# Layer 2's attention branches: three stages, or one stage of 48 steps

### What is the reference?

```python
def _L2_attn_ref(x, wq, wk, wv, wgq, wgk, wgv, r_out_w, gate_local_w, gate_remote_w, w_out):
    ...
    local = _local_window_attn(Q, K, V)      # per block of 32: softmax(Q Kw / sqrt(8) + mask) Vw
    GQ = (x @ wgq)...
    GK = _pool_to_latents(x @ wgk)...        # mean over chunks of the sequence, 64 latents
    GV = _pool_to_latents(x @ wgv)...
    lsc = jnp.einsum('bhsd,bhnd->bhsn', GQ, GK) / np.sqrt(LAT_HD).astype(np.float32)
    lsc = jnp.where(lmask[None, None], lsc, -jnp.inf)
    lp = jax.nn.softmax(lsc, axis=-1)
    rem = jnp.einsum('bhsn,bhnd->bhsd', lp, GV)
    rem = rem.transpose(0, 2, 1, 3).reshape(Bx, Sx, LATENT_DIM) @ r_out_w
    ...
    gl = jax.nn.sigmoid(jnp.einsum('bhsd,hd->bhs', Q, gate_local_w))[..., None]
    gr = jax.nn.sigmoid(jnp.einsum('bhsd,hd->bhs', Q, gate_remote_w))[..., None]
    out = gl * local + gr * rem
    out = out.transpose(0, 2, 1, 3).reshape(Bx, Sx, D_MODEL)
    return out @ w_out
```

### Which lines change?

The three stages become one. q and k are projected into all eight PSUM banks; the masked copies of k are cut from PSUM by ScalarE (chunks 1 and 3) and VectorE (0 and 2), with no unmasked copy of k in SBUF. The padded copy of x goes too: windows are copied from the normed x. The latent keys and values are built before the first step, the latent mask by GpSimd in steps 4 to 8. The 32 local and 16 latent steps run as one sequence of 48. Fronts run three steps ahead, a step's output products come one step after its transposes, and the latent output copy moves from VectorE to ScalarE. Score tiles remain four deep, PSUM pairs two deep.

```diff
-def l2_window(nc, m, inp, r):
+def l2_branches(nc, m, r, w, gate_w):
     STEPS = TOK // (2 * WIN)
+    ALL = STEPS + NT
+    AHEAD = 3
...
+    KCHUNKS = ((0, 2), (1, 3))
+    ORDER = (("k", 0), ("k", 1), ("q", 0), ("k", 2), ("k", 3), ("q", 1), ("q", 2), ("q", 3))
...
+        ps = own.enter_context(psum(nc, "branches", [P, 8, CH]))
+        vps, sps, tps, ops = (ps[:, 2 * i:2 * i + 2, :] for i in range(4))
+        proj = {unit: ps[:, (4, 5, 6, 7, 1, 3, 0, 2)[i], :] for i, unit in enumerate(ORDER)}
...
# gpsimd
+                for s in range(AHEAD):
+                    prepare(s)
+                pool.memset(gk[:], 0.0).then_inc(blocks_zeroed, 1)
+                pool.memset(gv[:], 0.0).then_inc(blocks_zeroed, 1)
+                for s in range(ALL):
+                    k = s % 4
                     pool.wait_ge(maxed, s + 1)
                     pool.tensor_tensor(x[:, k], x[:, k], st[:, k, 0, :]..., ALU.subtract)
                         .then_inc(less_max, 1)
+                    if s + AHEAD < STEPS:
+                        prepare(s + AHEAD)
+                    if 4 <= s < 9:
+                        latent_blocks(s, s - 4)
...
# tensor
+                for unit in ORDER:
+                    kind, c = unit
+                    pe.matmul(proj[unit], w[:, 0 if kind == "q" else 1, :], m.xn[:, cs(c)], start=True, stop=True)\
+                      .then_inc(q_raw if kind == "q" else k_raw, 1)
+                pe.wait_ge(k_cut_act, 4)
+                pe.wait_ge(pooled, 3)
+                pe.matmul(cps[0:LD, 0:NL], r.wg[:, 2, :], pm[:], start=True, stop=True)
+                pe.matmul(cps[:, NL:NL + LD], pool2[:].rearrange("p a n -> p (a n)"), r.wg[:, 3, :], start=True, stop=True)\
+                  .then_inc(kv_raw, 1)
+                pe.wait_ge(q_ready, 2)
+                pe.wait_ge(q_ready_act, 2)
+                pe.wait_ge(k_cut, 8)
+                pe.wait_ge(k_cut_act, 8)
+                pe.wait_ge(padded, 2)
...
+                def turn(s):
+                    k, par = s % 4, s % 2
                     pe.wait_ge(p_ready, s + 1)
+                    if s >= 2:
                         pe.wait_ge(pt_ready, s - 1)
-                        pe.wait_ge(local_ready, (s - 1) * 4)
...
+                def weigh(s):
+                    k, par = s % 4, s % 2
                     pe.wait_ge(pt_ready, s + 1)
+                    if s == 1:
+                        pe.wait_ge(blocks, 9)
+                    if s >= 2:
+                        pe.wait_ge(out_ready, outs_before(s - 1))
...
-                def body(s, k):
-                    if not isinstance(s, int) or s + 2 < STEPS:
-                        front(s + 2, k % 2)
-                    back(s, k)
+                for s in range(AHEAD):
+                    front(s)
+                for s in range(ALL):
+                    if s + AHEAD < ALL:
+                        front(s + AHEAD)
+                    if STEPS <= s + AHEAD + 1 < ALL:
+                        latent_query(s + AHEAD + 1 - STEPS)
+                    turn(s)
+                    if s:
+                        weigh(s - 1)
+                weigh(ALL - 1)
# scalar
+                def cut(c):
+                    act.wait_ge(k_raw, raw_count(("k", c)))
+                    for g in range(4):
+                        act.activation(kg[:, g, WIN + c * CH:WIN + (c + 1) * CH], proj["k", c], ACT.Copy, scale=m.hmod[:, g:g + 1])\
+                           .then_inc(k_cut_act, 1)
...
+                cut(KCHUNKS[1][0])
+                copy_q(0)
+                cut(KCHUNKS[1][1])
+                copy_q(2)
...
+                for s in range(ALL):
+                    par = s % 2
+                    if s + 1 < ALL:
+                        exp(s + 1)
                     act.wait_ge(turned, s + 1)
+                    if s >= 2:
                         act.wait_ge(out_raw, s - 1)
                     act.activation(pt[:, par].rearrange("p a n -> p (a n)"), tps[:, par, :], ACT.Copy).then_inc(pt_ready, 1)
+                    if s >= 2:
+                        pick(s - 2)
+                    if s + AHEAD < STEPS:
+                        values(s + AHEAD)
+                    if STEPS <= s + AHEAD + 1 < ALL:
+                        latent_query(s + AHEAD + 1 - STEPS)
...
# vector
+                dve.tensor_reduce(pm[:], m.xn[:].rearrange("p (n c) -> p n c", c=CHUNK), AX.X, ALU.add).then_inc(pooled, 1)
...
+                cut(KCHUNKS[0][0])
+                dve.wait_ge(pooled, 1)
+                dve.tensor_scalar(pm[:], pm[:], 1.0 / CHUNK, None, ALU.mult).then_inc(pooled, 1)
+                dve.wait_ge(pooled, 2)
+                dve.tensor_copy(pool2[:], pm[:].unsqueeze(1).to_broadcast([P, 2, NL])).then_inc(pooled, 1)
+                cut(KCHUNKS[0][1])
+                copy_q(1)
+                copy_q(3)
                 dve.wait_ge(masks_set, 12)
...
+                for s in range(AHEAD):
+                    front(s)
                 dve.wait_ge(kv_raw, 1)
+                dve.wait_ge(blocks_zeroed, 2)
                 dve.tensor_tensor(gk[0:LD], cps[0:LD, 0:NL]..., ALU.mult).then_inc(blocks, 1)
                 for i in range(4):
                     for half in range(2):
...
                         dve.tensor_copy(gv[rows, i, HD * h:HD * h + HD], cps[rows, NL + HD * h:NL + HD * h + HD])
                            .then_inc(blocks, 1)
+                for s in range(ALL):
+                    middle(s)
+                    if s + AHEAD < ALL:
+                        front(s + AHEAD)
+                    if s < 2:
+                        dve.tensor_scalar(gate_w[:, s, :], m.head_ones[:], ...)
```

More of the change, by code:

```diff
@@ L1929, in l2_window @@
[L1929 to L1950, removed]
+        pm, pool2 = sb("pooled_mean", [P, NL]), sb("pooled", [P, 2, NL])
@@ new lines, in l2_branches, with at, tile @@
+        gk, gv = sb("latent_keys", [P, LH, NL]), sb("latent_values", [P, 4, P])
+        gq = sb("latent_q", [P, 2, P])
+        ps = own.enter_context(psum(nc, "branches", [P, 8, CH]))
+        vps, sps, tps, ops = (ps[:, 2 * i:2 * i + 2, :] for i in range(4))
+        proj = {unit: ps[:, (4, 5, 6, 7, 1, 3, 0, 2)[i], :] for i, unit in enumerate(ORDER)}
+        cps = proj["k", 1]
+        with stage(nc, "gates", "q_raw", "k_raw", "q_ready", "q_ready_act", "k_cut", "k_cut_act", "padded", "masks_set", "v_zeroed",
+                   "mask_set", "pooled", "kv_raw", "blocks_zeroed", "blocks", "q_masked", "x_copied", "v_raw", "lq_raw", "lq_ready",
+                   "scored", "v_masked", "shifted", "maxed", "less_max", "exped", "totaled", "inverted", "p_ready", "turned",
+                   "pt_ready", "out_raw", "out_ready") as (
+                block, gates, q_raw, k_raw, q_ready, q_ready_act, k_cut, k_cut_act, padded, masks_set, v_zeroed,
+                mask_set, pooled, kv_raw, blocks_zeroed, blocks, q_masked, x_copied, v_raw, lq_raw, lq_ready,
+                scored, v_masked, shifted, maxed, less_max, exped, totaled, inverted, p_ready, turned,
+                pt_ready, out_raw, out_ready):
+            raw_count = lambda unit: [u for u in ORDER if u[0] == unit[0]].index(unit) + 1
+            def at(t, s):
+                return t[:, s * KW:s * KW + KW]
+            def tile(t, n):
+                return t[:, n * P:(n + 1) * P]
@@ L1977, in _, with prepare @@
                 pool.memset(mask0[:, 0, 0:WIN], NEG).then_inc(masks_set, 1)
-                def prepare(s, par):
-                    if not before(s, 2):
+                pool.memset(vm[:], 0.0).then_inc(v_zeroed, 1)
+                def prepare(s):
+                    par = s % 2
+                    if s >= 2:
                         pool.wait_ge(scored, s - 1)
                         pool.wait_ge(v_raw, s - 1)
-                    if before(s, 1):
-                        pool.wait_ge(padded, 3)
-                    pool.tensor_tensor(qm[:, par], at(r.q, s, 0).rearrange("p (b i) -> p b i", b=2).unsqueeze(2)
+                    for b in range(2):
+                        first = s * KW + (b - 1) * WIN
+                        if first < 0:
+                            pool.tensor_copy(xw[:, par, b, :, WIN:KW], m.xn[:, 0:WIN].unsqueeze(1).to_broadcast([P, 2, WIN]))\
+                                .then_inc(x_copied, 1)
+                        else:
+                            pool.tensor_copy(xw[:, par, b], m.xn[:, first:first + KW].unsqueeze(1).to_broadcast([P, 2, KW]))\
+                                .then_inc(x_copied, 1)
+                    if s < 2:
+                        pool.wait_ge(q_ready_act, 1)
+                    elif s == TOK // NCH // KW:
+                        pool.wait_ge(q_ready_act, 2)
+                        pool.wait_ge(q_ready, 2)
+                    pool.tensor_tensor(qm[:, par], at(r.q, s).rearrange("p (b i) -> p b i", b=2).unsqueeze(2)
                                        .to_broadcast([P, 2, 4, WIN]),
@@ L1988, in prepare, with latent_blocks @@
```

(127 more changed lines are left out.)

258 lines of the change are left out of this document (37 added, 221 removed).

### What did one profiled run look like?

One profiled execution on the slowest core, in us unless ns is written; L12 is line 12 of the kernel. 1 busy time (PEld: TensorE's weight loads), 2 busy tenths in 40 slices (PEclk: granted clock), 3 DMA queues, 4 the chain that ended last, 5 costly groups with the idle time before them and its releaser, 6 DMA issues. The chain is left out here.

```text
span 2064.4 us, 30821 instructions
## 1 busy us (share of the span) xinstructions
PE 1729.7 (84%) x10655; PEld 1118.2 (54%) x10655; DVE 1427.2 (69%) x2106; ACT 1198.2 (58%) x2024; POOL 1132.3 (55%) x1023
## 2 busy tenths in 40 slices
PE   6647999999578587676888999899999999999988
PEld 3314777789443366443553555555555555555564
DVE  3656777763255588665238888888888888888883
ACT  4373333336246376234347877778787777777860
POOL 1234455523200466211334788888888888888881
PEclk8678999997689899897999999999999999999999
DMA  3102222221000000002213999989989899999983
GB/s 76 29 27 84 73 82 82 78 67 32 24 14 0 13 1 1 0 1 81 76 45 66 164 165 158 157 153 159 159 163 161 156 164 164 161 161 158 165 159 61
DMA packets 632550, 193.08 MB, mean 94 GB/s; under 512 B 591601, under 2 KB 624130, under 8 KB 632398
## 3 DMA queue, kind: packets, MB, share of 16 engines
q1 hardware_dynamic: 624006, 167.56, 44.9%
q0 software_dynamic: 8224, 23.51, 3.7%
q10 hardware_dynamic: 168, 0.06, 0.0%
HBM read 36.90 MB, written 12.48 MB: 24 GB/s over the span
## 5 line engine op out<-in xcount | busy, mean ns | idle before, releaser
L2966 DVE TENSOR_REDUCE half_max<-scores 128x1 f32<-128x1024 f32 x512 | 614.8, 1219 | 134.3 <-PE scores L2748 129.0
L2665 POOL TENSOR_TENSOR p_low<-p,p_high 128x2048 f16<-128x2048 f32 (+15 forms) x256 | 576.1, 2250 | 153.2 <-ACT p_high L2892 130.3
L2748 PE MATMUL scores<-k_high,q_pair 128*128 128x512 f16 x1024 | 303.7, 378 | 68.6 <-ACT p L2877 63.9
L2877 ACT ACTIVATE p<-scores,exp_bias 128x1024 f32<-128x1024 f32 (+7 forms) x384 | 317.4, 861 | 68.5 <-DVE exp_bias L2971 66.0
L2892 ACT ACTIVATE p_high<-p 128x2048 f16<-128x2048 f32 (+15 forms) x256 | 282.6, 1104 | 43.5 <-DMA pT_high<-p_high 33.2
L2748 PE MATMUL scores<-k_low,q_pair 128*128 128x512 f16 x1024 | 304.2, 379 | 0.0
L2768 PEld LDWEIGHTS scores<-v_pair,pT_high 128*128 128x128 f16 x2176 | 149.4, 98 | 104.1 <-issue 59.2
L2768 PE MATMUL scores<-v_pair,pT_low 128*128 128x129 f16 x2176 | 183.8, 220 | 9.9 <-DMA pT_low<-p_low 9.3
L2768 PE MATMUL scores<-v_pair,pT_high 128*128 128x129 f16 x2176 | 186.4, 220 | 3.5 <-DMA pT_high<-p_high 3.2
L2768 PEld LDWEIGHTS scores<-v_pair,pT_low 128*128 128x128 f16 x2176 | 145.1, 98 | 44.9 <-DMA pT_low<-p_low 13.8
L2748 PEld LDWEIGHTS scores<-k_low,q_pair 128*128 128x128 f16 x1024 | 99.2, 97 | 121.7
(11 more groups left out here) (499 smaller groups left out, 3257.2 us busy)
## 6 DMA issues: line engine op xcount, KB each, us to landing
pT_high<-p_high SPq DMA_TRANSPOSE x256, 3.6
pT_low<-p_low SPq DMA_TRANSPOSE x256, 3.7
slots<-zero_row SPq DMA_DIRECT2D x1, 3036.0 KB, 14.1
slot_rows<-slots SPq DMA_DIRECT2D x23, 132.0 KB, 2.4
slots_out<-expert_out SPq DMA_DIRECT2D x23, 128.0 KB, 1.8
w_up<-in_L_ffn_inter_w_dram SPq DMA_DIRECT2D x1, 2048.0 KB, 9.1
x_tokens<-in_L_attn_x_dram SPq DMA_DIRECT2D x4, 256.0 KB, 3.4
dispatched<-moe_rows SPq DMA_DIRECT2D x1, 1024.0 KB, 11.5
```

What stands on the lines that cost most here:

```text
L2665: pool.tensor_tensor(flat(pl[:, buf, b0:b0 + n, :]), flat(p32[:, buf, b0:b0 + n, :]), flat(ph[:, buf, b0:b0 + n, :]), ALU.subtract).then_i ...
L2748: mm = pe.matmul(ps[:, b.start + i, :], q, k[:, par, cs(2 * half + i)], start=start, stop=not start)
L2877: act.activation(flat(p32[:, buf, b0 + first:b0 + first + w, :]), flat(ps[:, banks(p, half), :])[:, 0:w * P], ACT.Exp, bias=bias[:, p:p + ...
L2966: dve.tensor_reduce(mx[:, p % 2, half:half + 1], flat(ps[:, b[half], :]), AX.X, ALU.max, negate=True)\
```

### What were the times without the change?

| what | value |
|---|---|
| time, median of 3 runs | 2067.01 us (2066.27 to 2069.74) |
| profiled execution: its time, its span | 2066.19 us, 2064.4 us |
| busy share of the span: PE, DVE, ACT, POOL | 84%, 69%, 58%, 55% |
| mean granted TensorE clock | 0.933 of full speed |
| layer 2's attention, first q product to last latent output copy | 683.6 to 909.3 us of the span |

### What did the forecast say?

No engine was full: three stages ran one behind another, and joined steps would be bound by nearly level TensorE and VectorE. Gains 12 + 10 + 15 - 2 + 4 + 12 = 51 us gave 2016 us, range 2007 to 2031.

### Faster or slower?

The kernel now needs 2.3% less time.

| | before | after |
|---|---|---|
| time, median | 2068.38 us | 2022.38 us |
| ratio to the kernel before | | 0.977 (95% interval 0.9747 to 0.9793) |
| profiled execution: its time, its span | 2066.19, 2064.4 us | 2017.0, 2015.2 us |
| first projection product (q before, k after) to first gate product | 226.8 us | 178.3 us |
| the rest of the span | 1837.6 us | 1836.9 us |

The changed kernel is 46.0 us faster by the medians. Its executions took 2017.0, 2022.36 and 2022.39 us; a fourth took 4186.78 us, twice the others, is left out of the ratio, and its cause stays open.

A forecast was written before the change was run, and what follows sets the result against it.

The forecast's parts named there:

- the latent keys and values built among them: Their blocks, about 2 us of VectorE work, stay on the path and are subtracted from the gain.
- a drain and a refill: Branches take 3 and 6 us beyond their steps; one drain and one refill go, taking back 4 us.
- The start: Ahead of first scores: keys cut straight from PSUM by two engines while GpSimd makes masks, about 12 us less.
- The wait for ScalarE's copy: TensorE's 0.69 us wait per step in both branches is filled by the previous step's output products.
- The local step: Local branch: 3.60 us falls to 3.22, TensorE 2.91 and VectorE 2.98 nearly level; 32 x 0.38 = 12 us.
- The latent step: Latent branch: 3.82 us falls to 3.2, TensorE 3.13 and VectorE 3.08; 16 x 0.62 = 10 us.
- The break: The 15 us between local and latent branches goes entirely.
- The way to a slower kernel: Shared banks and four score buffers chain the engines: 4.5 us a step, about 2075 us; slower given 0.02.
- The smaller gain from GpSimd's mask work: GpSimd's latent mask work within five local steps reduces the gain; called more likely than a slower kernel, no size given.

### Why the prediction held in its sum, and where its steps missed

The attention took 48.5 us less in the trace (whole kernel: 2068.4 to 2022.4 us, 46.0 less, ratio 0.977). The main cause is twofold, and each half was shown alone. Joining three stages into one, with steps in their old order, made the attention 31.0 us shorter: its start fell from 25.7 to 11.4 us and the 15 us between the branches vanished. Putting the output products one step behind the transposes, with the three stages kept, made it 29.0 us shorter: TensorE no longer stands still for 0.69 us a step while ScalarE copies the transposed weights. Both together reach 48.5 and not 60.0 us, mainly because the change also moved one small copy on ScalarE to a bad place. With that copy alone put back, the attention took 8.0 us less; with a look-ahead of two steps in place of three, 2.2 us less. If these two add up, 1.3 us stay open.

The terms, by the distance of VectorE's first operations, and what had been forecast:

| part | before | after | difference | forecast |
|---|---|---|---|---|
| first projection product to first local scores on VectorE | 25.7 | 11.4 | -14.3 | -12 |
| local steps 2 to 32 | 107.9 | 96.2 | -11.7 | -10 (-12 for the steps, +2 for the latent keys and values built among them) |
| latent steps 1 to 16 | 57.9 | 52.6 | -5.3 | -10 |
| all between and behind | 35.3 | 18.1 | -17.2 | -19 (-15 for the break, -4 for a drain and a refill) |
| sum | 226.8 | 178.3 | -48.5 | -51 |

That the sum came within 2.5 us is in part luck: the latent steps and the break gave 4.7 and 1.8 us less than forecast, the start and the local steps 2.3 and 1.7 more.

- **The start**, forecast 12 us shorter because keys are cut from PSUM by two engines while GpSimd builds the masks, and because VectorE and GpSimd had worked largely one after the other before: 14.3 us, but that reading of the kernel before was wrong. There VectorE's four masked copies of k (8.3 us, from 693.9 us on) lay beside GpSimd's preparations (12.4 us, from 693.9 to 706.3), and it was GpSimd that TensorE waited for. By the two traces most of the gain is that GpSimd begins 10 us earlier, with the projections. It also has less to do, as the padded copy of x is gone (its copy alone took 2.85 us), and its small operations are quicker: setting the 128x64 mask to zero took 0.15 us for 1.23. The cut of the keys by two engines matters for where the new start ends, since VectorE now ends last. No run took these parts of the start one by one.
- **The wait for ScalarE's copy** as the thing that the later output products fill: right. With them put back behind the same step's transposes, and all else as in the change, the 0.69 us returned, the step was 3.60 us again, and the attention took 20.4 us more. The look-ahead of three steps has no part in it: with two, the attention took 2.2 us less.
- **The local step**, put at 3.22 us since TensorE and VectorE were thought to hold each other up at nearly level loads: the size was right (3.21) by luck, its make-up was not. The steady step is 3.06 us, which is VectorE's five operations back to back (0.69 + 0.69 + 0.68 + 0.20 + 0.81 = 3.07); no hand-over cost shows. The difference to the mean of 3.21 is 4.5 us over 30 steps, and what was put among the steps answers for nearly all of it: 2.2 us of VectorE for building the latent keys and values, forecast as 2 in a term of its own, and 2.1 us for the four selects of the latent mask.
- **The latent step**, put at 3.2 us: this is the step that failed most. It measured 3.50, and the term gave 5.3 us for the 10 forecast. The prediction took TensorE's 3.82 us less its wait of 0.69 and saw no new wait. But the change copies the next latent query on ScalarE behind its wait for the transposes, the copy of the transposes and the output copy, where the kernel before had it ahead of them. ScalarE works in program order, so the query comes late, TensorE's score product waits for it (7.0 us over 15 steps), and VectorE for the scores (7.8 us). With this copy alone moved ahead of the wait, the latent step took 3.08 us and the attention 8.0 us less, 170.3 us. In three stages with the new order, where the copy had its old place, the latent step was 3.01 us. In one stage with the old order the late copy cost nothing that shows (3.82 us, as before), since TensorE was busy with the output products while ScalarE made it.
- **The break** and one drain and refill, forecast at 19 us: 17.2. The third step of look-ahead lengthened the end, from the last latent scores to the first gate product: 12.2 us, and 9.8 with two steps.
- **The way to a slower kernel**, shared banks and four score buffers tying the engines into one chain of 4.5 us a step: it did not come about. Behind the first three, no local step took over 3.82 us and no latent step over 4.11; in the steady local steps the only waits left on TensorE are for VectorE. The forecast's own figure for this case does not come out of its terms: 216 us for 200 and a start 12 us shorter make 2071 us, not 2075.
- **The smaller gain from GpSimd's mask work**, named as a risk: real, at 2.1 us. With the four selects left out the local steps took 94.1 us for 96.2.

### What carries over to other kernels?

Where an engine in the middle of a step only waits for a copy of what it has just made, give it the step before's consumers of that copy: that one reordering took 3.60 us steps to 3.07, and more look-ahead in its place did nothing. When moving work between positions in an in-order engine's program, check for each small copy who waits for it: 0.27 us of ScalarE, placed behind a wait, cost 0.4 us in each of 16 steps. And read a stage boundary by the stretch from the last full step to the next one: the break here held 7.4 us of VectorE's work in 15 us, and joining the stages gave more than its length, since the start of the first stage shrank as well: there GpSimd's 12.4 us of preparations had waited for a meeting of all engines, though masks, zeros and windows of x need nothing from the stage before it.

### What did the runs show of the hardware?

- VectorE's product of two SBUF tensors and a GpSimd operation slow each other. Alone (GpSimd idle, latent branch before) the 128x512 product took 0.69 us; started 0.25 us before the end of GpSimd's subtraction, 0.80; started 0.04 us behind a 1.14 us select of 32x1024 it took 1.63. It thus ended 0.53 us after the select did, about when it would have if held up for nearly all of the select. GpSimd's subtraction, started 0.45 us before that product ended, took 1.35 us instead of 1.04. VectorE's reductions, with one SBUF input, kept their 0.68 us in the same steps. The Trainium skill, "SBUF — State Buffer", section "SBUF: two separate sides", states that of a VectorE instruction with two SBUF inputs and a GpSimd instruction that reads SBUF, the one that starts first has the ports they share for its whole length, and that the other fully blocks. The trace agrees in kind. Where a full block would make 0.69 + 1.10 = 1.79 us the product took 1.63, where it would make 1.04 + 0.45 = 1.49 us the subtraction took 1.35, and where it would make 0.69 + 0.25 = 0.94 us the product took 0.80. So here 0.14 to 0.16 us of the second operation was overlapped each time.
- Around a stage boundary TensorE's granted clock was low. In the 15 us break before, with TensorE busy for 4.8 us, its mean was 0.62 of full speed, so a good part of it at the lower of the two levels (1.2 of 2.4 GHz); in the break of the kernel with only the steps reordered it was 0.53. The first 25.7 us had 0.70. In the joined stage the start had 0.85 and the latent branch 1.00 (0.93 before). What the clock was worth can be read in two places. From the first value product of the local branch to VectorE's first scores it was 0.50 before, the lower level, and 1.00 in the changed kernel, and the way took 3.01 and 1.69 us: 1.3 us of the start's 14.3. In the latent branch with the old order of a step it was 0.93 in three stages and 1.00 in one, and the 15 steps took 57.9 and 57.3 us, so the clock is not what shortened the steps.
